# GpSimd takes over the complex scan and the inner sum of the last layer in a pipelined two-layer network

## The edit

The complex scan moves from VectorE to GpSimd. It is written anew there: a product, a sum of real and imaginary terms into `s_hist`, and a sum with the next input into `s_w`, each a `tensor_tensor`. ScalarE copies `s_hist` to `s_all`, in step 3, and makes the negated imaginary part, `ax_neg`. The factors `a4` move to GpSimd too, and so does the sum over inner units of the feed-forward: eight products and eight sums per pair of chunks in place of eight products with diagonal matrices on TensorE (`ffn_g`, and `w2_d`, which it used, go away). VectorE's remaining operations of `front` move to other steps. On TensorE the `w_ax` products go from step 0 to steps 0 and 1, the bias products from steps 3 and 4 to steps 1 and 2, and the first of the three `g_out` products from step 5 to step 4.

```diff
 # GpSimd
+            def scan_start(c2):
+                pool.wait_ge(u_cp, c2 + 1)
...
+                    pool.tensor_tensor(s_w[:, :, :], s_hist[:, CT - 1, :, :], u_first[:, :, :],
+                                       ALU.add).then_inc(s_init, 1)
+                pool.wait_ge(s_init, c2 + 1)
+            def scan_step(c2, i):
+                at = slice(HB * i, HB * i + HB)
+                pool.tensor_tensor(m3[:, at, :, 0:2], a4[:, at, :].rearrange("p b (c k) -> p b c k", c=2),
+                                   bc(s_w[:, :, :], 2, 2), ALU.mult).then_inc(s_m, 1)
+                pool.wait_ge(s_m, CT * c2 + i + 1)
+                pool.tensor_tensor(s_hist[:, i, :, :], m3[:, at, :, 0], m3[:, at, :, 1], ALU.add).then_inc(s_red, 1)
+                if i < CT - 1:
+                    pool.wait_ge(s_red, CT * c2 + i + 1)
+                    pool.tensor_tensor(s_w[:, :, :], s_hist[:, i, :, :], m3[:, at, :, 2], ALU.add).then_inc(s_next, 1)
+                    pool.wait_ge(s_next, (CT - 1) * c2 + i + 1)
+            def scan_factors(c1):
+                pool.wait_ge(a_cp, c1 + 1)
+                pool.wait_ge(a_inv, 2 * c1 + 2)
+                pool.wait_ge(a_root, c1 + 1)
+                pool.tensor_tensor(fac_a[:, :], root[:, 0, :], inv_a[:, :], ALU.mult).then_inc(a_fac, 1)
+                pool.wait_ge(a_fac, c1 + 1)
+                pool.tensor_tensor(a4[:, :, 0:4:3], bc(ax[:, 0, 0, :], 2, 2), bc(fac_a[:, :], 2, 2),
+                                   ALU.mult).then_inc(a_a4, 1)
+                pool.tensor_tensor(a4[:, :, 2], ax[:, 0, 1, :], fac_a[:, :], ALU.mult).then_inc(a_a4, 1)
+                pool.wait_ge(a_neg, c1 + 1)
+                pool.tensor_tensor(a4[:, :, 1], ax_neg[:, :], fac_a[:, :], ALU.mult).then_inc(a_a4, 1)
+                pool.wait_ge(a_a4, 3 * c1 + 3)
+        INNER_AT = ((5, 6, 7), (0, 1, 2, 3, 4))
+            def inner_sum(pair, kks):
+                for kk in kks:
+                    pool.wait_ge(q_re, NK * pair + kk + 1)
+                    pool.tensor_tensor(g_t[:, :], relu[:, kk, :], bc(w2[:, kk], 1, 2 * CH),
+                                       ALU.mult).then_inc(g_mul, 1)
+                    pool.wait_ge(g_mul, NK * pair + kk + 1)
+                    old = bc(b2[:, 0], 1, 2 * CH) if kk == 0 else g_s[:, :]
+                    pool.tensor_tensor(g_s[:, :], g_t[:, :], old, ALU.add).then_inc(g_acc, 1)
+                    pool.wait_ge(g_acc, NK * pair + kk + 1)
+            def tick(k, par, rnn, front, scan, gru, y_, ffn, pair):
+                if scan:
+                    scan_start(c2)
+                    for i in range(CT):
+                        scan_step(c2, i)
+                if ffn:
+                    inner_sum(pair, INNER_AT[par])
+                if front:
+                    scan_factors(c1)
 # TensorE, in the steps of tick
-                        scan_ax(odd, range(4))
+                        scan_ax(odd, range(2))
+                    if front and j == 1:
+                        scan_ax(odd, range(6, 8))
-                    if scan and j == 3:
-                        bias(gate(0, par), 0, True)
-                        bias(gate(1, par), 1, True)
                     if scan and j == 4:
-                        bias(gate(2, par), 2, False)
-                        pe.wait_ge(s_s, 2 * c2 + 2)
                         pe.wait_ge(x_cp, 2 * c2 + 2)
...
-                    if scan and j == 5:
                         scan_y((2,))
...
                     if front and j == 0:
-                        scan_ax(odd, range(4, 8))
+                        scan_ax(odd, range(2, 6))
+                    if scan and j == 1:
+                        bias(gate(0, par), 0, True)
+                    if scan and j == 2:
+                        bias(gate(1, par), 1, True)
+                        bias(gate(2, par), 2, False)
                     if scan and j == 4:
+                        pe.wait_ge(s_s, 2 * c2 + 2)
                         scan_y((0, 1))
...
-                    if ffn:
-                        ffn_g(pair, FFN_AT[par].get(j, ()))
                     if ffn and par == 0 and j == 5:
-                        pe.wait_ge(g_cp, pair + 1)
+                        pe.wait_ge(g_acc, NK * pair + NK)
                         pe.matmul(bank[7][:, 256:512], w_y[:, :], g_s[:, :], start=True, stop=True).then_inc(q_mm, 1)
 # ScalarE
+                    if scan and j == 3:
+                        act.wait_ge(s_red, CT * c2 + CT)
+                        for h in range(2):
+                            rows = slice(64 * h, 64 * h + 64)
+                            act.activation(s_all[rows, 0:2, :, HB * h:HB * h + HB],
+                                           s_hist[rows, :, :, :].rearrange("p t b c -> p c t b"),
+                                           ACT.Copy).then_inc(s_s, 1)
                     if front and j == 2:
+                        if not (isinstance(c1, int) and c1 == 0):
+                            act.wait_ge(a_a4, 3 * c1)
                         act.activation(ax[:, :, :, :], bank[4][:, 0:256], ACT.Copy).then_inc(a_cp, 1)
+                    if front and j == 4:
+                        act.activation(ax_neg[:, :], ax[:, 0, 1, :], ACT.Copy, scale=-1.0).then_inc(a_neg, 1)
...
+                        if not (isinstance(c1, int) and c1 == 0):
+                            act.wait_ge(s_next, (CT - 1) * c1)
-                    if ffn and par == 0 and j == 4:
-                        act.wait_ge(g_mm, pair + 1)
-                        act.activation(g_s[:, :], bank[7][:, 0:2 * CH], ACT.Identity,
-                                       bias=b2[:, 0:1]).then_inc(g_cp, 1)
 # VectorE, in the steps of tick: scan_start, scan_mul, scan_sum, scan_all, gate_factor and a_quads go;
 # magnitude and rsqrt_guess stay behind step 2, and then
+                    if front and j == 3:
+                        a_denominator(c1)
+                    if front and j in (4, 5):
+                        a_inverse(c1, j - 4)
+                    if front and j in (3, 4, 5):
+                        rsqrt_u(c1, j - 3)
+                        rsqrt_y(c1, j - 3)
```

More of the change, by code:

```diff
@@ L149, in build @@
         ax = sb("ax", [128, 2, 2, NI])
+        ax_neg = sb("ax_neg", [128, NI])
         ax2 = sb("ax2", [128, 2, 2, NI])
@@ L164, in build @@
         s_w = sb("s_w", [128, HB, 2])
-        s_end = sb("s_end", [128, HB, 2])
+        s_hist = sb("s_hist", [128, CT, HB, 2])
         s_all = sb("s_all", [128, 3, CT, B])
@@ L182, in build @@
         relu = sb("relu", [128, NK, 2 * CH])
-        w2_d = sb("w2_d", [128, NK, 64])
+        g_t = sb("g_t", [128, 2 * CH])
         g_s = sb("g_s", [128, 2 * CH])
@@ L205, in build @@
             sem(n) for n in ("split_w", "split_b", "split_c", "r_mm", "r_h16", "r_h", "r_low"))
-        (a_mm, a_cp, a_sq, a_mag, a_y, a_yy, a_myy, a_den, a_inv, a_root, a_fac, a_a4, a_xc, a_roll, a_xn, u_mm, u_cp, s_init, s_m, s_red, s_s,
+        (a_mm, a_cp, a_sq, a_mag, a_y, a_yy, a_myy, a_den, a_inv, a_root, a_fac, a_neg, a_a4, a_xc, a_roll, a_xn, u_mm, u_cp, s_init, s_m, s_red, s_next, s_s,
          y_mm, x_cp, x_1, v_inv, v_out) = (sem(n) for n in (
-             "a_mm", "a_cp", "a_sq", "a_mag", "a_y", "a_yy", "a_myy", "a_den", "a_inv", "a_root", "a_fac", "a_a4", "a_xc", "a_roll", "a_xn",
-             "u_mm", "u_cp", "s_init", "s_m", "s_red", "s_s", "y_mm", "x_cp", "x_1", "v_inv", "v_out"))
+             "a_mm", "a_cp", "a_sq", "a_mag", "a_y", "a_yy", "a_myy", "a_den", "a_inv", "a_root", "a_fac", "a_neg", "a_a4", "a_xc", "a_roll", "a_xn",
+             "u_mm", "u_cp", "s_init", "s_m", "s_red", "s_next", "s_s", "y_mm", "x_cp", "x_1", "v_inv", "v_out"))
         (g_rmm, g_zmm, g_cmm, g_rs, g_zs, g_oz, g_hs, g_rh16, g_rh, g_rlo, g_zhs, g_h16, g_h, g_hlo) = (
@@ L212, in build @@
                              "g_zhs", "g_h16", "g_h", "g_hlo"))
-        (y_pe, y_cp, i_mm, i_cp, q_re, q_mm, q_x, w2_set, o_mm, g_mm, g_cp, stored) = (sem(n) for n in (
-            "y_pe", "y_cp", "i_mm", "i_cp", "q_re", "q_mm", "q_x", "w2_set", "o_mm", "g_mm", "g_cp", "stored"))
+        (y_pe, y_cp, i_mm, i_cp, q_re, q_mm, q_x, o_mm, g_mul, g_acc, stored) = (sem(n) for n in (
+            "y_pe", "y_cp", "i_mm", "i_cp", "q_re", "q_mm", "q_x", "o_mm", "g_mul", "g_acc", "stored"))
         block = ctx.enter_context(nc.Block())
@@ L262, in _ @@
             pool.memset(vinv_i[:, :], 0.0).then_inc(zeros_set, 1)
-            pool.memset(s_end[:, :, :], 0.0).then_inc(zeros_set, 1)
             pool.memset(s_all[:, :, :, :], 0.0).then_inc(zeros_set, 1)
@@ L272, in split_recurrent, with split_biases @@
                 pool.wait_ge(split_w, 2)
-            def inner_weights():
+            def split_biases():
                 pool.wait_ge(ld_l1, L1_LOADS)
[L277 to L282, removed]
                 pool.memset(ones_b[:, :], 1.0).then_inc(split_b, 1)
@@ L312, in attention @@
                     k_heads(c + 1, 1 - par)
-                    if 9 <= c < 12:
```

(69 more changed lines are left out.)

## The computation

```python
# a recurrence: h = tanh(x_t @ Wx + b + h @ Wh)
# the complex scan, 64 units, from its output (a and xc are complex)
a = complex(a2[..., 0], a2[..., 1]) * (rsqrt(a_mag2) * sigmoid(log(a_mag2)))
u = einsum('mn,bln->blm', Vinv, x_roll)
_, s = associative_scan(combine, (a, a * u), axis=1)     # s_t = a_t * (s_{t-1} + u_t)
h = einsum('mn,bln->blm', V, s) + xc
x = x + h.real @ w_out.T
# a GRU over x: Z, R = sigmoid(...), H~ = tanh(xh + R * H @ Whh.T + bhh), Y = H_new @ Whq.T + bhq
# the feed-forward over Y, 64 units with 16 inner units each
s = einsum('btd,dm->btm', Y, Win) + bin_
h = relu(s[..., None] * W1 + b1)
g = einsum('btmh,mh->btm', h, W2) + b2
x = x + einsum('btm,md->btd', g, Wout) + bout
```

## Baseline

| what | value |
|---|---|
| time, median of 3 | 501.78 us (500.64 to 502.36) |
| the profiled execution | 501.09 us, span 499.3 us |
| busy over the span | TensorE 431.8 us (86%), VectorE 348.4 (70%), ScalarE 248.7 (50%), GpSimd 70.9 (14%) |
| GpSimd after 192 us | 0.00 us |
| 330 to 359 us | TensorE busy 26.68 of 29.00 us, VectorE 23.39, ScalarE 17.88, GpSimd 0.00 |
| granted TensorE clock | 0.94 from 0 to 192 us, 0.50 from 192 to 480 us |

### Its profile

One profiled execution on the slowest core, in us unless ns is written; L12 is line 12 of the kernel. 1 busy time (PEld: TensorE's weight loads), 2 busy tenths in 40 slices (PEclk: granted clock), 3 DMA queues, 4 the chain that ended last, 5 costly groups with the idle time before them and its releaser, 6 DMA issues.

```text
span 499.3 us, 13266 instructions
## 1 busy us (share of the span) xinstructions
PE 431.8 (86%) x4530; PEld 317.1 (64%) x4530; DVE 348.4 (70%) x1883; ACT 248.7 (50%) x1207; POOL 70.9 (14%) x53
## 2 busy tenths in 40 slices
PE   5798989996989985888997998998998998997765
PEld 3586778884634454776676676676676776665432
DVE  4667657569422677888788788788788788788441
ACT  2323333331234655556656756755755756643534
POOL 4345655985000000000000000000000000000000
PEclk9989999999599996555555555555555555555556
DMA  8100000000000000000000000000000000000000
GB/s 232 36 2 1 3 1 1 4 1 1 2 0 1 1 1 2 2 2 2 2 1 13 1 1 12 0 0 11 0 0 11 0 0 12 1 2 13 1 0 21
DMA packets 6098, 4.98 MB, mean 10 GB/s; under 512 B 2370, under 2 KB 5380, under 8 KB 6052
## 3 DMA queue, kind: packets, MB, share of 16 engines
q1 hardware_dynamic: 5476, 4.17, 3.0%
q10 hardware_dynamic: 576, 0.21, 0.2%
HBM read 3.33 MB, written 1.05 MB: 9 GB/s over the span
## 4 chain that ended last, share of the span: by engine, by line
PE 57%; DVE 31%; ACT 6%; issue 4%; DMA 0%; DVEq 0%; ACTq 0%
PE psum L624 7%; PE psum L586 5%; PE psum L595 5%; PE psum L493 5%; PE psum L613 4%; PE psum L535 3%; PE psum L526 2%; DVE rh_hi L1266 2%; ACT g_r L834 2%; DVE rh_lo L1279 2%; DVE s_all L1255 2%; PE psum L403 2%; PE psum L711 2%; DVE hg_lo L1330 2%; DVE hg_hi L1326 2%
## 5 line engine op out<-in xcount | busy, mean ns | idle before, releaser
L592 PEld LDWEIGHTS psum<-hg_hi,w_lo 128*128 128x128 f16 x254 | 27.5, 108 | 52.7 <-DVE hg_hi L1326 47.0
L834 ACT ACTIVATE g_r<-psum 128x16 f32<-128x16 f32 x128 | 23.5, 184 | 74.1 <-PE psum L596 73.1
L592 PE MATMUL psum<-hg_hi,w_lo 128*128 128x16 f16 x254 | 43.4, 189 | 17.8 <-DVE hg_hi L1326 17.6
L1266 DVE TENSOR_TENSOR rh_hi<-g_r,hg 128x16 f16<-128x16 f32 x127 | 22.2, 175 | 31.8 <-ACT g_r L834 30.1
L624 PE MATMUL psum<-relu,w_d 128*64 128x256 f32 x128 | 43.3, 651 | 1.2 <-ACT relu L895 1.2
L854 ACT ACTIVATE add<-psum 128x16 f32<-128x16 f32 x128 | 23.9, 187 | 40.1 <-PE psum L596 37.8
L843 ACT ACTIVATE h_rnn<-psum,b_rnn 128x16 f32<-128x16 f32 x128 | 35.6, 278 | 14.8 <-PE psum L596 14.4
L595 PE MATMUL psum<-hg_lo,w_lo 128*128 128x16 f16 x254 | 36.9, 179 | 4.4
L1287 DVE TENSOR_TENSOR r_lo<-h_rnn,r_hi 128x16 f16<-128x16 f32 x128 | 22.4, 175 | 25.9 <-ACT r_hi L844 16.0
L593 PE MATMUL psum<-hg_hi,w_hi 128*128 128x16 f16 x254 | 39.6, 174 | 0.0
L299 POOL TENSOR_TENSOR kbd<-kv,kmask 128x1024 f32<-128x1024 f32 x16 | 30.8, 1927 | 49.4 <-PE psum L471 35.1
(11 more groups left out here) (213 smaller groups left out, 1350.3 us busy)
## 6 DMA issues: line engine op xcount, KB each, us to landing
out_t<-x_all SPq DMA_DIRECT2D x8, 128.0 KB, 1.9
x_all<-in_x SPq DMA_DIRECT2D x3, 256.0 KB, 5.9
w_ff<-in_w_ff SPq DMA_DIRECT2D x1, 512.0 KB, 5.6
w_rec<-in_w_rec SPq DMA_DIRECT2D x1, 256.0 KB, 4.8
w_qkv<-in_w_qkv SPq DMA_DIRECT2D x1, 192.0 KB, 2.5
x_all<-in_x SPq DMA_DIRECT2D x1, 192.0 KB, 4.0
c_w<-in_c_w SPq DMA_DIRECT2D x1, 192.0 KB, 5.5
w_gx<-in_w_gx SPq DMA_DIRECT2D x1, 192.0 KB
```

What stands on the lines that cost most here:

```text
L592: pe.matmul(ps, w_lo[:, w, :], hi, start=False, stop=False, skip_group_check=True)
L834: act.activation(g_r[:, :], gate(0, odd)[:, cols], ACT.Sigmoid).then_inc(g_rs, 1)
```

## Timing with the edit

Change in run time: +6.2%.

The changed kernel takes 532.25 us (531.16 to 533.56, 4 runs) where the kernel before took 501.33 us (500.64 to 502.36, 4 runs): a ratio of 1.0616, 95% interval 1.0584 to 1.0648. The span of the profiled execution is 530.1 us against 499.3. The granted TensorE clock is 0.50 in both kernels from 300 to 400 us, so it does not tell them apart.

What follows compares the result with a forecast made beforehand. It took VectorE's scan to hold steps 0 to 3 and TensorE's f32 matmuls steps 4 to 7: 501.8 - 46 + 6, near 462 us, with a little stalling 464 us, range 446 to 490.

Steps and rivals of the forecast that it cites:

- Off the path: Second-half ticks: the change takes TensorE's inner sum and VectorE's scan work off the path holding the steps, together 4.2 us a tick.
- The sum: Whole kernel: 501.8 us minus 46 us over 14 full ticks plus 6 us at the end, near 462 us.
- TensorE's inner sum holds 7% of the chain, so up to 35 us.: Second half, on TensorE: pieces of 0.66 us hold 7% of the chain, about 2.2 us in each of 16 ticks.
- VectorE holds steps 0 to 3, some 0.4 us in each.: Steps 0 to 3 of a tick: four scan operations a step on VectorE, some 0.4 us uncovered in each.
- 2 us a tick: VectorE's scan work: some 0.4 us in each of four steps plus half of s_all, counted as gain.
- 46 us: Gain over 14 full ticks at 3.3 us each, taken down from 4.2 for ScalarE's s_all copies and step latency.
- GpSimd's own speed: GpSimd: 0.13 us plus 1.77 ns an element; scan 6.4 us, inner-sum term 1.4 us, 26.8 us for two ticks.
- The end of the kernel: Very end: eight inner-sum terms in a row on GpSimd cost 11 us, where TensorE kept pace with ScalarE; 6 us lost.
- The way to slower that was named: Small GpSimd operations of 0.5 us, scan 12 us, ScalarE standing at step 3: near 535 us; slower given chance 0.10.

## Review

### Why the prediction was wrong

The forecast was 464 us (446 to 490), 7% faster; the kernel became 6.2% slower. **The main cause of the outcome: while GpSimd executes a 128x256 product or sum of the inner sum, which reads SBUF for 0.61 to 0.73 us, VectorE's instructions with two SBUF operands stand still (a hold), and these make up VectorE's part of the GRU's own chain.** With the same GpSimd time spent on memsets, which only write, the kernel took 504.22 us, 1.0091 of the kernel before, in place of 1.0616. With the same number of such products and sums added to the kernel before, on tiles that nobody uses, it went from 499.51 to 537.03 us.

- **"Off the path" engine, no price for sharing.** The sum had terms for TensorE, VectorE and GpSimd's own speed, and none for what GpSimd does to VectorE: it was put at nothing without a reason. That is the step that failed and turned the sign; by the difference to the run with memsets the term is worth about 26 us. VectorE ran 368 instructions fewer and was as busy as before (349.8 and 348.4 us); with the memsets it was busy 309.8 us, so 40.0 us of its busy time went with GpSimd's reading. In the changed kernel the two-operand `hg_lo`, the f16 remainder of the new h, took 0.72 us in place of 0.17 under a GpSimd sum; a one-operand reciprocal that began inside a GpSimd product kept its 0.34 us; none of the 140 two-operand instructions that ran inside a memset was held. The Trainium skill, page "SBUF — State Buffer", section "Who interferes with whom", states that VectorE and GpSimd share a read and write port pair, and that a VectorE instruction with two SBUF inputs contends with a GpSimd instruction that reads SBUF, not with one that only writes. The runs agree with the second statement; the port pair itself no trace shows. The trace of the kernel before had the warning: GpSimd is idle in the second layer, so none of VectorE's durations there had been measured beside a working GpSimd, but in the first layer a two-operand VectorE product, `qin`, took 0.95 and 1.13 us under GpSimd's products, where its median is 0.28.
- **"TensorE's inner sum holds 7% of the chain, so up to 35 us."** A share of the chain is not what goes away with the work. With the scan on GpSimd, taking the inner sum off TensorE without doing it anywhere took the kernel from 1.0108 to 0.9715 of the kernel before, about 20 us. In a step of the run without it tanh and the new h took 0.87 us at the place where the inner sum's 1.05 us had stood on the chain; in the kernel before they had run beside it.
- **"VectorE holds steps 0 to 3, some 0.4 us in each."** These 0.4 us were the scan's. With the scan on GpSimd, TensorE's products moved and the inner sum still on TensorE the kernel took 504.87 us, 1.0108 of the kernel before: a loss of about 5 us where 2 us a tick had been put down as gain, before both gains together were taken down to 46 us. Without any inner sum the four steps went from 9.21 to 8.67 us in an odd tick (`par` 1) and from 9.25 to 8.54 us in an even one: 0.14 and 0.18 us a step, part of it TensorE's. In the odd tick's four steps VectorE's busy time fell by 1.41 us (7.94 to 6.53) and the steps by 0.54, so most of what went had filled time in which VectorE would have waited. For two ticks, both offloads together, the gain to be had was 1.97 us (37.99 to 36.02), against 6.6 forecast.
- **GpSimd's own speed** was estimated well: a scan took 7.3 us (6.4 forecast), a term of the inner sum 1.6 us with its gaps (1.4), and the scan's small operations 0.22 to 0.25 us. The end of the kernel lost 7.7 us (6 forecast), since TensorE waits for the last terms there.
- **The way to slower that was named** (small operations of 0.5 us, ScalarE waiting at step 3) gave 535 us, near the measured time, but by luck: the small operations were half as long, and in the full ticks of the changed kernel the waits show none of ScalarE or TensorE for GpSimd. Such waits of 1.3 and 0.5 us in an even tick appear only once the holds are gone, with the memsets.

In one account, on the basis of 501.3 us before and each run's ratio: both offloads with nobody doing the inner sum would give 487 us; GpSimd busy for it without reading, with its late results and its longer end, 506 us; GpSimd reading as well, the changed kernel's 532 us. So holds cost 26 us, waits and the end 19 us, and 14 us were gained. Even without the holds the forecast would have failed: 506 us lies outside its range, since the gain was 14 us and not 46, and waits and the end cost 19 us and not 8. Moving the scan and TensorE's products alone was no gain; how much of the 1% lost there is the scan on GpSimd and how much the moved products stays open, as neither was run by itself.

### What to carry to other kernels

Before work is given to GpSimd, look at what VectorE executes at that time: if its critical instructions read two SBUF operands, each long GpSimd instruction that reads SBUF can hold one of them until it ends, whoever uses the result (here 26 us, and 37.5 us when the work was pure addition). Look also for a stretch of the trace at hand where both engines already work: one shape at two lengths on VectorE shows the hold before any change. And before a share of the chain is booked as a gain, ask what the next chain is in that stretch: no GRU step of a full tick fell under 2.06 us in any run, and 35 us on the chain were worth about 20.

### What the runs showed of the hardware

- The hold concerns the scan instruction and `scalar_tensor_tensor` as well as `tensor_tensor`: `hg` took 0.60 us in place of 0.20, and the mean of `rsq` went from 286 to 402 ns. A held instruction ended after GpSimd's by 0.02 to 0.04 us (`tensor_tensor` of 128x16), 0.08 to 0.09 us (the scan instruction) or 0.13 to 0.16 us (`rsq` and `rsq_u`, 128x128), in the changed kernel.
- The profile counts a held instruction as busy, so a held VectorE looks like a loaded one; what gives it away is the same operation and shape at two lengths (0.17 and 0.72 us).
- An instruction that began no later than GpSimd's was not held: `rh_lo` and GpSimd's product both start at 362.96 us, and `rh_lo` took its 0.17 us.
- Short GpSimd instructions (0.22 to 0.46 us) hold little: in the run without the inner sum `hg_lo` had a mean of 200 ns against 175 before, and single ones took 0.31 us, under a product of 0.43 us.
